# The broadcast copy of a bias is issued in step 13 instead of step 16

## The diff under test

The one dma_start that broadcasts b2 to all 128 partitions is issued in step 13 instead of step 16. In both places it stands behind that step's store of x. What waits for it, VectorE in step 18, is as before.

```
                     sp.dma_start(dst, src).then_inc(init_out[st.slot(1, 4)], 16)
-                if st.t == HEAD:
+                if st.t == HEAD - 3:
                     sp.dma_start(b2_bc[:], b2.rearrange("(a e) d -> a e d", a=1).broadcast_to([P, E, D])).then_inc(b2_in, 16)
                 if st.later(-1, HEAD) and st.at(-1, GRAPHS):
                     xta_load(st, -1)
```

## The program it belongs to

```
x = x + gnn(layernorm(x), adj, adj, b)          # 128 graphs of 128 nodes, 256 channels
x = x + moe(layernorm(x), Wr, br, W1, b1, W2, b2)

def gnn(x, W1, W2, b):                          # here W1 and W2 are both adj
    A = einsum('od,bdn->bon', W1, x); C = einsum('od,bdn->bon', W2, x) + b
    return max(relu(A[:, :, None, :] + (C - A)[:, :, :, None]), axis=-1)

def moe(x, ...):                                # 8 experts, the best 2 for each token
    ...                                         # router, top 2, slots with a capacity
    h = gelu(einsum('ecd,edf->ecf', expert_in, W1) + b1)
    expert_out = einsum('ecf,efd->ecd', h, W2) + b2
    ...                                         # weighted sum of each token's two rows
```

## The kernel as it stood

| | |
|---|---|
| median of 3 runs | 1591.44 us (1591.33 to 1592.56) |
| the profiled execution: its time, its span | 1595.31 us, 1593.6 us |
| TensorE matmul busy, mean granted clock | 1533.3 us (96% of the span), 0.992 |
| VectorE, ScalarE, GpSimd busy | 1002.7, 995.4, 844.4 us |
| chain of waits that ended last | TensorE 91%, DMA 3%, VectorE 2%, issue 2%, ScalarE 1% |
| last two stores of x that SyncE's queue issues before 83 us (steps 12 and 13) | issued in the 5.36 us from 77.17 us |
| b2's copy | 1024 KB written, issued at 104.01 us, 8.5 us to landing |
| the transposing load of tile 1's xt | issued at 101.07 us |
| the last scatter that it waits for | issued from 97.82 us, landed 2.49 us later |

### Its profile

How to read it: one execution, slowest core, us unless ns; L and a number is a source line. 1 busy time by engine, 2 the same in 40 slices (tenths; PEclk the granted TensorE clock), 3 DMA queues, 4 the chain that set the end, 5 groups by cost and what they waited for, 6 DMA issues and landing times.

```text
span 1593.6 us, 50021 instructions
## 1 busy us (share of the span) xinstructions
PE 1533.3 (96%) x14511; PEld 1331.9 (84%) x14511; DVE 1002.7 (63%) x3594; ACT 995.4 (62%) x2205; POOL 844.4 (53%) x796
## 2 busy tenths in 40 slices
PE   5679999999999999999999999999999999999995
PEld 2348888888888888888888888888888888888884
DVE  5875667667666666766766666676666666543332
ACT  7865666666666666666666666666666666455552
POOL 2635656655555565665555556566555555532222
PEclk9999999999999999999999999999999999999998
DMA  8875655566565665655555577665666645533222
GB/s 290 285 144 101 119 110 119 103 118 102 107 112 100 115 119 109 119 107 109 109 107 110 99 116 118 110 119 102 116 106 107 108 93 102 103 56 42 43 39 24
DMA packets 335463, 175.96 MB, mean 110 GB/s; under 512 B 248496, under 2 KB 324848, under 8 KB 335088
## 3 DMA queue, kind: packets, MB, share of 16 engines
q1 hardware_dynamic: 274560, 86.75, 28.9%
q0 software_dynamic: 50160, 69.24, 24.6%
q10 hardware_dynamic: 10496, 16.78, 3.1%
HBM read 35.93 MB, written 87.60 MB: 78 GB/s over the span
## 4 chain that ended last, share of the span: by engine, by line
PE 91%; DMA 3%; DVE 2%; issue 2%; ACT 1%; POOL 0%; SPq 0%; POOLq 0%; DVEq 0%; ACTq 0%
PE ps_all L983 44%; PE psy L1117 43%; PE psa L983 2%; DMA out<-res,tok 1%; DMA records<-rec,dest 1%; PE psl L983 1%; DMA xta<-rec 1%; DMA w_bytes<-in_L_ffn_W 0%; POOL records L453 0%; ACT w_bytes L513 0%; PE pss L1043 0%; PE pss L1038 0%; PE ps_all L1032 0%; DMA xin<-in_x 0%; DVE stats L636 0%
## 5 line engine op out<-in xcount | busy, mean ns | idle before, releaser
L983 PE MATMUL ps_all<-xt,w_bytes 128*128 128x256 f16 (+1 forms) x6816 | 735.5, 265 | 3.6 <-DMA xt<-records 3.3
L476 POOL DMA_INDIRECT out<-res,tok x263 | 424.6, 1614 | 584.0 <-DVE res L928 472.8
L1117 PE MATMUL psy<-w_bytes,hidden 128*128 x6312 | 712.4, 273 | 1.3 <-DVE res L917 1.1
L983 PEld LDWEIGHTS ps_all<-xt,w_bytes 128*128 x6816 | 638.4, 98 | 81.5 <-issue 6.2
L1117 PEld LDWEIGHTS psy<-w_bytes,hidden 128*128 128x128 f16 x6312 | 609.9, 98 | 76.3 <-issue 1.7
L942 DVE SCALAR_TENSOR_TENSOR hidden<-h,hidden 128x512 f16<-128x512 f32 x528 | 341.7, 689 | 445.9 <-ACT hidden L601 444.9
L587 ACT ACTIVATE h<-ps_all,b_col 128x256 f32<-128x256 f32 (+1 forms) x1136 | 432.4, 459 | 239.0 <-PE ps_all L983 177.9
L453 POOL DMA_INDIRECT records<-rec,dest x256 | 270.0, 1055 | 99.8 <-issue 77.6
L601 ACT ACTIVATE hidden<-h 128x512 f16<-128x512 f32 x528 | 306.4, 642 | 0.0
L555 ACT ACTIVATE shift<-amax,gb_col 128x1 f32<-128x1 f32 x128 | 37.7, 294 | 175.6 <-DVE amax L967 174.1
L445 POOL TENSOR_SCALAR var_eps<-mv 128x1 f32<-128x1 f32 x128 | 119.8, 936 | 47.9 <-DVE mv L641 47.6
(11 more groups left out here) (138 smaller groups left out, 751.3 us busy)
## 6 DMA issues: line engine op xcount, KB each, us to landing
xin<-in_x SPq DMA_DIRECT2D x64, 256.0 KB, 3.4
out<-xin SPq DMA_DIRECT2D x128, 128.0 KB, 2.2
w_bytes<-in_L_ffn_W ACTq DMA_DIRECT2D x14, 1024.0 KB, 7.5
out<-res,tok POOLq DMA_INDIRECT x263
records<-rec,dest POOLq DMA_INDIRECT x256
xt<-records SPq DMA_TRANSPOSE x142, 4.1
hidden<-in_L_ffn_W ACTq DMA_DIRECT2D x2, 1024.0 KB, 7.4
meta<-records SPq DMA_DIRECT2D x121, 9.0 KB, 3.1
```

Source lines behind the costliest of these rows:

```text
L476: pool.indirect_dma_start(out=out, out_offset=bass.IndirectOffsetOnAxis(ap=tok[:, st.slot(off, 8), h:h + 1], axis=0), in_=res[:, slot, h, ...
L983: ins = pe.matmul(psum, a, b, start=n == 0, stop=n == len(parts) - 1)
L1117: ins = pe.matmul(psy[:, h, :], hidden[:, slot, k, c * SLOTS + h * P:c * SLOTS + (h + 1) * P], mats[h % len(mats)][kw], start=c == 0 and n ...
```

## On the chip

The kernel needs nearly the same time, 0.24% less.

The kernel before was run 22 times: median 1595.32 us (1591.33 to 1598.45). The changed kernel, 22 times too: median 1591.43 us (1588.31 to 1594.43). The ratio is 0.9976 with a 95% interval of 0.9968 to 0.9984, so the change makes the kernel faster by 0.24%, or 3.9 us between the medians. Note that the first three runs of the kernel before (median 1591.44 us) lie at the lower end of what it does over more runs.

The account below looks back on a forecast made before the run. The prediction took TensorE, held by transfers, to bound the kernel where the change acts. From 1591.4 us it subtracted 4.0 us (2.70 of wait plus 1.32 of clock) to reach 1587.4 us, range 1585.6 to 1589.8.

Parts of the forecast that it names:

- The wait and the clock: Before graph 17's router product: TensorE's 2.70 us idle goes and the down-projection behind regains 1.32 us, together 4.0 us.
- xta would be there near 108 us: Graph 17's transposing load in step 16, issued about 0.5 us earlier, lands ahead of TensorE's need at 111.2 us.
- The place where the time ended: Whole kernel: predicted at 1587.4 us, range 1585.6 to 1589.8; faster by over 0.2% at chance 0.72.
- the first term of the sum: Whole kernel before the change, taken as 1591.4 us, from which the 4.0 us gain was subtracted.
- The copy in quiet DMA engines: Step 13: b2's copy meets DMA engines 0.20 busy from 84 to 88 us, takes 8.5 us, over near 91 us.
- The side effects: Around step 13: the copy may delay graphs 18 and 19's x load, first scatters and tile 0's xt by 1-2 us.
- The wait of 3.33 us for tile 1's xt: Ahead of tile 1's up-projection: stays, as its load waits for scatters landing near 100.3 us at GpSimd's pace.
- The way to a slower kernel: Steps 13 and 14: the copy holds up scatters 8.5 us, tile 1 starts later, 1595.9 us; chance of slower 0.03.

Follow-up runs that it names:

- run 22: Not a label but a count, from "was run 22 times": the kernel before, median 1595.32 us; the changed kernel, also 22 times, median 1591.43 us.

## Review

### Why the prediction was right about the cause and wrong about the time

The main cause of the measured gain is the order of two transfers on SyncE's queue. Before, the 1 MB copy of b2 was issued half a microsecond ahead of the transposing load of graph 17's xta. That load then took 9.17 us to land, TensorE sat idle for 2.70 us until it was there, and the down-projection behind the wait ran 6.67 us at a lowered clock instead of 5.35 us. With the copy put back into step 16 beside the one in step 13, the wait (2.38 us), the slow load (8.98 us) and the slow down-projection (7.01 us) came back, and the kernel took 1.0007 (0.9998 to 1.0016) of the time before. With the copy in step 16 but issued behind that load instead of ahead of it, all of the gain was there: 0.9977 (0.9967 to 0.9987), against 0.9976 (0.9968 to 0.9984) for the change.

On this the Trainium skill's page "DMA: Bandwidth & Descriptors", section "Queues, rings and completion order", says that SyncE's transfers share one row of rings and that each DMA engine consumes a ring's descriptors in order. The traces agree: behind the copy the load took 9.17 us, and ahead of it TensorE had no wait for it. No run issued the copy on another engine's queue, so whether it would hold up the load from there is open.

Point by point:

- The wait and the clock, forecast to be worth 2.70 + 1.32 = 4.0 us: right. From the start of tile 1's up-projection to that of tile 2's the kernel before took 17.0 us, the changed one 12.8 and 12.5 us in its two traces, which is 4.3 and 4.5 us less. The medians differ by 3.9 us. That xta would be there near 108 us is not shown, only that TensorE did not wait for it.
- The place where the time ended, 1587.4 us with a range of 1585.6 to 1589.8 us: wrong. The measured median is 1591.43 us. The step that failed is the first term of the sum, the time before. The 4.0 us were subtracted from 1591.44 us, the median of three runs that agreed within 1.3 us; over 22 runs the kernel before has a median of 1595.32 us and spreads over 7 us. From that level the same subtraction gives 1591.3 us. The sign was there to be seen: the profiled execution of the kernel before took 1595.31 us, 3.9 us above the median of the three timed runs.
- Where that spread comes from: in the six traces the first up-projection starts at 94.3 to 97.2 us, but the time from there to the end of the span hardly varies among the kernels that issue the copy just ahead of the load of graph 17's xta, and, with one exception, hardly among the others. It is 1593.6 - 95.05 = 1498.6 us before and 1498.1 us with the copy in both steps; 1494.1 us in both traces of the change, and 1493.8 us with the copy behind the load. (With the copy in step 17 it is 1495.5 us; tile 1's up-projection took 7.66 us there against 6.71 to 7.08 us in the others.) So apart from the order of the two transfers these executions differ mostly in the first 97 us, before the expert work, and the granted clock differs there too. From 68 to 72 us, before any of these copies is issued, it was 0.50 in the two traces whose first up-projection starts at 96.78 and 97.18 us, 0.78 in the two with 95.05 us (one before, one changed), and 1.00 in the two with 94.26 and 94.40 us. That the runs without a trace differ for the same reason is argued, not shown; in those of the changed kernel the fastest (1588.31 us) has a mean clock of 0.994 and the slowest (1594.43 us) of 0.988.
- The clock here is read as two levels: 0.50 of full speed is 1.2 GHz, 1.00 is 2.4 GHz, and a value between them is a stretch that had both. The Trainium skill's page "TensorE: Matmul & The Clock Gate", Part 1, says that the number of matmuls at the low level when a kernel starts varies from one run of the same kernel to the next. The two traces of the changed kernel agree: it had 0.50 from 68 to 72 us in the one and 0.78 in the other, and 0.62 and 1.00 from 88 to 92 us.
- The copy in quiet DMA engines, forecast to land near 91 us: it was issued at about 84 us and took 4.8 us instead of 8.5 us, so it was over by 89 us. The duration had been taken from a stretch in which the DMA engines were 0.86 to 1.16 busy (104 to 112 us before). Nothing hung on it.
- The side effects, a microsecond or two for the x load of graphs 18 and 19, for the first scatters and for tile 0's xt, to be absorbed in the wait for tile 1's xt: not seen to come with the change. VectorE took up graph 18's x at 91.46 us (91.42 before), and in the second trace of the change the first up-projection started at 95.05 us, exactly as before. The later start in the first trace, 96.78 us, has no wait on a transfer ahead of it; TensorE's clock was 0.62 just before. The wait did not absorb it: tile 1's up-projection started 1.86 us later there too, as the last scatter that its load waits for landed at 102.26 us instead of 100.31 us.
- The wait of 3.33 us for tile 1's xt, forecast to stay: right, it is 3.46 and 3.61 us. It too has a second price, which the change leaves in place: tile 1's up-projection behind it takes 6.98 and 6.71 us (6.83 us before, at a clock of 0.59 from 104 to 108 us), and tile 2's takes 5.40 us.
- The way to a slower kernel, scatters held up for 8.5 us: it didn't happen. The last scatter landed 4.21 and 2.77 us after its issue in the two traces, against 2.49 us before.

### What to carry to other kernels

Look for a large transfer that is issued just ahead of a small one on the same queue, when an engine on the critical path waits for the small one: the cure is the order of the two, and moving the large one by a single place was worth as much here as moving it three steps. A wait of TensorE is priced with what it does to the clock of the work behind it; here 2.70 us of idle time and 1.32 us of slower matmuls behind it made 4.0 us. And an absolute forecast needs more than three runs to stand on: when the profiled execution differs from them by as much as the effect, the range has to hold that too.

### What the runs showed of the hardware that was not expected

The same 1 MB broadcast took 8.5 us to land ahead of the transposing load in step 16, 5.6 us right behind it, 6.6 us in step 17, and 4.8 and 5.0 us in step 13 (the two traces of the change). And a kernel whose first three runs agreed within 0.08% spread over 0.45% in 22 runs, while in the six traces the part from the first up-projection on repeated within 0.5 us for each order of the two transfers, the copy in step 17 aside.
